# Row maxima of attention taken by halves of 512 keys, and a reordered prologue

### What does this kernel compute?

```python
qkv = x @ qkv_w.T + qkv_b
q, k, v = jnp.split(qkv, 3, axis=-1)            # 16 heads of 16 columns
scores = jnp.einsum('bhqd,bhkd->bhqk', q, k) / np.sqrt(HEAD_DIM)
attn = jax.nn.softmax(scores, axis=-1)
context = jnp.einsum('bhqk,bhkd->bhqd', attn, v)
x = _layernorm(x + context @ out_w.T + out_b)
x = _layernorm(x + _L0_ffn_ref(x, ...))         # 8 experts, top 2, and a shared one
```

### What was edited?

The row maxima of one rows turn are taken as two reductions of 512 columns, each signalled by its own matmul; each half of a PSUM buffer is given back on its own; per head one further operation of VectorE joins the two maxima of each query. In the prologue GpSimd clears q_r as well as k_r, ScalarE issues the three DMAs of the keys of head 0, and the DMAs of the rows of minus one come after the loads of head 1.

```diff
-        rmax = sb("rmax", [P, 2, NT])
+        rmax = sb("rmax", [P, 2, NT, NHALF])
+        smax = sb("smax", [P, 2, NT])
@@ sync
-            for r in range(RING):
-                sp.dma_start(k_r[KS:KM, r, :].bitcast(F32), minus[:, :]).then_inc(minus_in, 16)
...
-            load_high(0)
+            load(0, HIGH_ROWS, high_in, sides=(0,))
             load_high(1)
+            for r in range(RING):
+                sp.dma_start(k_r[KS:KM, r, :].bitcast(F32), minus[:, :]).then_inc(minus_in, 16)
             load_low(0)
@@ gpsimd
-            nc.gpsimd.memset(k_r[32:64, :, :].bitcast(F32), 0.0).then_inc(padded, 1)
-            nc.gpsimd.memset(k_r[96:128, :, :].bitcast(F32), 0.0).then_inc(padded, 1)
+            for ring in (q_r, k_r):
+                for base in (96, 32):
+                    nc.gpsimd.memset(ring[base:base + 32, :, :].bitcast(F32), 0.0).then_inc(padded, 1)
...
-                pool.wait_ge(rows_free, NT * (n + 1))
+                pool.wait_ge(max_done, n + 1)
@@ scalar, after the first four evacuations
+            act.wait_ge(lo_done, 4)
+            act.wait_ge(padded, 4)
+            for j, part in enumerate(PLACES[1]):
+                act.dma_start(k_r[HIGH_ROWS + 16 * j:HIGH_ROWS + 16 * j + 16, 0, :].bitcast(F32),
+                              parts[0:16, 1, part, :].bitcast(F32)).then_inc(high_in[0], 16)
             act.wait_ge(w1_in, 32)
             split_w(1)
@@ vector
-            for base in (32, 96):
-                nc.vector.memset(q_r[base:base + 32, :, :].bitcast(F32), 0.0).then_inc(padded, 1)
...
-                dve.wait_ge(rows_done, n * NT + qt + 1)
-                nc.vector.tensor_reduce(rmax[:, n % 2, qt:qt + 1], ps_rows[i % 2][:, :], AX.X,
-                                        ALU.max).then_inc(rows_free, 1)
+                for j in range(NHALF):
+                    dve.wait_ge(rows_done, NHALF * (n * NT + qt) + j + 1)
+                    nc.vector.tensor_reduce(rmax[:, n % 2, qt, j:j + 1], ps_rows[i % 2][:, j * MM_N:(j + 1) * MM_N],
+                                            AX.X, ALU.max).then_inc(rows_free, 1)
+                if qt == NT - 1:
+                    dve.wait_ge(rows_free, NHALF * NT * (n + 1))
+                    nc.vector.tensor_tensor(smax[:, n % 2, :], rmax[:, n % 2, :, 0], rmax[:, n % 2, :, 1], ALU.max
+                                            ).then_inc(max_done, 1)
@@ tensor
-            def free(i):
+            def free(i, j):
...
                 if t[0] == "rows":
-                    pe.wait_ge(rows_free, t[1] * NT + t[2] + 1)
+                    pe.wait_ge(rows_free, NHALF * (t[1] * NT + t[2]) + j + 1)
+                    return
+                if j and turns[i][0] == "rows":
                     return
...
-                if j == 0:
-                    if qt == 0:
-                        pe.wait_ge(high_in[n % RING], loaded(n))
-                    free(i)
+                if j == qt == 0:
+                    pe.wait_ge(high_in[n % RING], loaded(n))
+                free(i, j)
...
-                if j == NHALF - 1:
-                    mm.then_inc(rows_done, 1)
+                mm.then_inc(rows_done, 1)
```

More of the change, by code:

```diff
@@ L169, in attention @@
         rows_free = sem("rows_free")
+        max_done = sem("max_done")
         cols_done = sem("cols_done")
@@ L215, in _, with load @@
             sp.wait_ge(padded, 4)
-            for r in range(RING):
-                sp.dma_start(k_r[KS:KM, r, :].bitcast(F32), minus[:, :]).then_inc(minus_in, 16)
-            def load(n, base, landed):
+            def load(n, base, landed, sides=(0, 1)):
                 b, h = n // NH, n % NH
@@ L226, in load @@
                     sp.wait_ge(parts_done, tiles_split(b, 2 * hf + 1))
-                for side, ring in enumerate((q_r, k_r)):
+                for side in sides:
+                    ring = (q_r, k_r)[side]
                     for j, part in enumerate(PLACES[side]):
@@ L235, in load_high @@
                 if n >= RING:
-                    sp.wait_ge(rows_done, NT * (n - RING + 1))
+                    sp.wait_ge(rows_done, NHALF * NT * (n - RING + 1))
                 load(n, HIGH_ROWS, high_in)
@@ L345, in split_max @@
                 k = n % 2
-                nc.gpsimd.tensor_tensor(mparts[:, k, HI, :].bitcast(F32R), rmax[:, k, :],
+                nc.gpsimd.tensor_tensor(mparts[:, k, HI, :].bitcast(F32R), smax[:, k, :],
                                         zeros[:, 0:NT], ALU.add).then_inc(m_split, 1)
                 pool.wait_ge(m_split, 2 * n + 1)
-                nc.gpsimd.tensor_tensor(mparts[:, k, LO, :].bitcast(F32R), rmax[:, k, :], mparts[:, k, HI, :],
+                nc.gpsimd.tensor_tensor(mparts[:, k, LO, :].bitcast(F32R), smax[:, k, :], mparts[:, k, HI, :],
                                         ALU.subtract).then_inc(m_split, 1)
@@ L577, in misc @@
                 _, m, o, chunk = turns[i]
-                free(i)
+                free(i, NHALF - 1)
                 if o is not None:
```

### What did one profiled run look like?

How to read it: one execution, slowest core, us unless ns; L and a number is a source line. 1 busy time by engine, 2 the same in 40 slices (tenths; PEclk the granted TensorE clock), 3 DMA queues, 4 the chain that set the end, 5 groups by cost and what they waited for, 6 DMA issues and landing times. The chain is left out here.

```text
span 2421.8 us, 59470 instructions
## 1 busy us (share of the span) xinstructions
PE 2359.6 (97%) x19578; PEld 1462.5 (60%) x19578; DVE 1913.5 (79%) x3354; ACT 1660.0 (69%) x3450; POOL 865.4 (36%) x1160
## 2 busy tenths in 40 slices
PE   7999999999999999999999999898999999999997
PEld 4344344344344344344344333687999999999997
DVE  6788988988988988988988997587666666665576
ACT  3778878877877877878887888554555555555455
POOL 1321221221221221221221100334567777777455
PEclk8999999999999999999999999898999999999998
DMA  4444544554554555555544542675844444444565
GB/s 104 75 98 81 105 95 78 106 99 79 100 100 79 100 118 99 123 119 98 97 72 67 89 76 41 188 215 164 215 78 75 75 74 76 75 75 80 134 210 176
DMA packets 183906, 254.90 MB, mean 105 GB/s; under 512 B 49336, under 2 KB 143768, under 8 KB 183200
## 3 DMA queue, kind: packets, MB, share of 16 engines
q1 hardware_dynamic: 157520, 215.09, 41.1%
q0 software_dynamic: 26112, 36.23, 9.2%
HBM read 94.22 MB, written 70.16 MB: 68 GB/s over the span
## 5 line engine op out<-in xcount | busy, mean ns | idle before, releaser
L478 DVE TENSOR_REDUCE rmax<-ps_rows 128x1 f32<-128x1024 f32 x1024 | 1245.4, 1224 | 151.4 <-PE ps_rows L546 128.3
L435 ACT ACTIVATE probs<-ps_cols 128x512 f32<-128x512 f32 x2048 | 1113.5, 598 | 167.6 <-PE ps_cols L560 90.4
L546 PE MATMUL ps_rows<-k_r,q_r 64*128 64x512 f32 x2048 | 754.2, 449 | 4.9 <-DVE rmax L478 3.2
L560 PE MATMUL ps_cols<-q_r,k_r 64*128 64x512 f32 x2048 | 755.0, 448 | 0.0
L571 PE MATMUL ps_o<-probs,v_st 128*32 128x256 f32 x8192 | 655.0, 391 | 0.0
L560 PEld LDWEIGHTS ps_cols<-q_r,k_r 64*128 64x128 f32 x2048 | 305.4, 185 | 403.0 <-ACT probs L435 300.5
L346 POOL TENSOR_TENSOR mparts<-rmax,zeros 128x8 fp32r<-128x8 f32 x128 | 26.1, 204 | 1166.2 <-DVE rmax L478 1166.2
L571 PEld LDWEIGHTS ps_o<-probs,v_st 128*32 128x32 f32 x8192 | 161.3, 108 | 381.4 <-ACT probs L435 265.8
L546 PEld LDWEIGHTS ps_rows<-k_r,q_r 64*128 64x128 f32 x2048 | 305.3, 186 | 20.9 <-DVE rmax L478 17.8
L1126 POOL DMA_INDIRECT sums_rows<-ff_u_out,ff_sum_row x136 | 218.2, 1605 | 72.6 <-POOL ff_sum_row L1119 59.3
L1467 DVE TENSOR_TENSOR ff_hid<-ff_hid,ff_ps_u 128x352 f32<-128x352 f32 x200 | 104.1, 520 | 151.1 <-PE ff_ps_u L1624 150.9
(11 more groups left out here) (243 smaller groups left out, 3547.6 us busy)
## 6 DMA issues: line engine op xcount, KB each, us to landing
q_r<-parts SPq DMA_DIRECT2D x768, 64.0 KB, 2.3
k_r<-parts SPq DMA_DIRECT2D x768, 64.0 KB, 2.4
ff_s_in<-sums_rows SPq DMA_DIRECT2D x64, 256.0 KB, 2.9
sums_rows<-zeros SPq DMA_DIRECT2D x66, 128.0 KB, 2.1
ctx_d<-ctx_sb SPq DMA_DIRECT2D x8, 1024.0 KB, 5.1
ff_c_in<-ctx_d SPq DMA_DIRECT2D x64, 128.0 KB, 2.2
ff_x_in<-in_x SPq DMA_DIRECT2D x64, 128.0 KB, 2.2
x_rows<-ff_u_in SPq DMA_DIRECT2D x64, 128.0 KB, 2.0
```

The costliest lines, as they stand in the source:

```text
L435: nc.scalar.activation(probs[:, g % PROBS, j * MM_N:(j + 1) * MM_N], ps_cols[i % BANKS][:, :], ACT.Exp, scale=SCALE).then_inc(exp_done, 1)
L478: nc.vector.tensor_reduce(rmax[:, n % 2, qt:qt + 1], ps_rows[i % 2][:, :], AX.X, ALU.max).then_inc(rows_free, 1)
L546: mm = pe.matmul(ps_rows[i % 2][:, j * MM_N:(j + 1) * MM_N], q_r[HIGH_ROWS:HIGH_ROWS + KP, n % RING, qt * P:(qt + 1) * P], k_r[HIGH_ROWS:H ...
L560: pe.matmul(ps_cols[i % BANKS][:, :], k_r[0:KP, n % RING, kt * P:(kt + 1) * P], q_r[0:KP, n % RING, j * MM_N:(j + 1) * MM_N], start=True, ...
```

### How fast was the old version?

| what | value |
|---|---|
| median of three runs (lowest, highest) | 2421.15 us (2417.98, 2421.77) |
| the profiled execution, its own time | 2423.48 us |
| its span | 2421.8 us |
| PE, DVE, ACT, POOL busy, share of the span | 97%, 79%, 69%, 36% |
| same, of the stretch from 600 to 800 us: PE, DVE, ACT | 200.00, 179.20, 161.09 us of 200 |
| row maxima, 128x1024, 1024 of them | 1245.4 us busy, 1224 ns each |
| DVE idle before them | 151.4 us, 128.3 of it until PE's rows |
| start of the first row maximum after a misc turn to the same of the next head, without a chunk | 10.74 us (1441.99 to 1452.73) |
| same, with a chunk | 11.82 us (709.15 to 720.97) |
| first rows matmul, first cols matmul | at 26.83 us, at 46.52 us |
| last row maxima, of the last two heads' lead | to about 1502 us |

### What was expected?

Attention was taken as bound by TensorE's order, VectorE close behind; 2421.15 us less 10 us (heads without a chunk) and 4 us (prologue) gave 2407 us, 2399 to 2423 in 8 of 10 cases.

### Faster or slower?

About level: a run takes 0.49% less time than it did.

| | before | after |
|---|---|---|
| median of five runs (lowest, highest) | 2419.28 us (2417.98, 2421.77) | 2407.29 us (2405.33, 2412.48) |
| the profiled execution (span) | 2423.48 us (2421.8) | 2412.48 us (2410.8) |
| row maxima | 1024 of 1224 ns, 1245.4 us | 2048 of 683 ns, 1260.7 us |
| DVE idle before them | 151.4 us | 105.8 us |

The ratio after to before is 0.9951, 95% interval 0.9940 to 0.9963: 12.0 us faster, by the interval 9 to 14.5 us. The profiled execution of after was the slowest of its five, and that of before (2423.48 us) lies above the five runs in the first row; the two traces differ by 11.0 us.

The account below looks back on a forecast made before the run.

Parts of the forecast that it names:

- 10 us in the heads without a chunk: Attention, 40 heads without a chunk: 0.25 us kept of a 0.37 us TensorE wait in each, 10 us in all.
- 4 us in the prologue: Prologue and first 16 turns: earlier first projections and ScalarE's DMA issues together bring 4 us.
- The price of a half reduction: VectorE's row maxima: two halves take about 1.20 us a turn, still under TensorE's 1.24 us.
- The way to a slower kernel: Heads without a chunk: halves of 0.65 us make VectorE need 11.3 us, about 2440 us; slower by over 0.2%: chance 0.15.
- the fixed 0.07 us: VectorE's reduction of 1024 columns: 1.14 us holds some 0.07 us besides the columns at 0.94 ns each.
- What of the 0.37 us is kept: Heads without a chunk: VectorE needs 10.5 us of a 10.74 us head, so 0.25 us of the wait is kept.
- Why the wait goes: Misc turn of a head without a chunk: a half given back after some 0.6 us removes TensorE's 0.37 us wait.
- Heads with a chunk: The other 88 heads: VectorE is idle for 1.29 us after the chunk, so they gain nothing.
- 3.4 us: Prologue: the lead kept until the first rows matmul, with ScalarE's DMA issues overlapping SyncE's but delaying its value evacuations.
- The first projections: Prologue: x_lo waits for VectorE's clearing of q_r though x_hi is there at 7.31; 3 us come off.
- 1 us more: First 16 turns of attention, whose double buffering is tight: a further gain of 1 us.

### Why was the prediction right, and where a step was off?

The forecast was 2407 us, 14 us below a median of 2421.15, from two terms: 10 us in the heads without a chunk and 4 us in the prologue. Measured were 2407.29 us and 12.0 us (ratio 0.9951, interval 0.9940 to 0.9963) below runs of before whose median of five is 2419.28 us. That the time fits to 0.3 us is luck: the starting value was 1.9 us too high and the gain 2 us too large.

**The main cause.** In 40 of 128 heads no chunk of projections follows the maxima, and VectorE and TensorE are both nearly full. Before, TensorE waited 0.37 us in such a head, with its cols matmul at 1440.85 and its rows matmul at 1441.22, until VectorE had reduced a whole buffer of 1024 columns. With halves both start together (1432.96 and 1432.97), and the head takes 10.39 to 10.48 us instead of 10.74. With the halves alone, the prologue as before, the kernel took 2413.21 us, ratio 0.9967 (0.9955 to 0.9979); its trace gains 9.1 us between the heads 15 and 126, in just those heads, and loses 1.4 us before them. With the prologue alone it took 2418.61 us, ratio 0.9989 (0.9980 to 0.9998).

**The price of a half reduction** was put at 0.60 us from start to start, 1.20 us a turn against TensorE's 1.24. It is 0.598 us. The way to a slower kernel, 0.65 us a half, did not come. But the working behind the 0.60 does not hold: 1024 columns at 0.94 ns are 0.96 us, which leaves a fixed 0.18 us of the 1.14 us, not 0.07 us, and two halves would then take 1.32 us. Measured are 0.06 us fixed and 1.06 ns a column (1.14 us and 2 x 0.598 us), so the fixed 0.07 us was near and the price of a column too low. That the sum fitted was in part luck.

**What of the 0.37 us is kept** was put at 0.25 us, since VectorE would need 10.5 us of the head. The mean distance between heads fell from 10.745 to 10.493 us, 0.25 us. VectorE needs 10.40 us, a little less than forecast, and has at most 0.07 us idle left; a few longer heads make up the difference to the 0.26 to 0.35 us of an ordinary one. In the longest, 11.59 us, TensorE waited 1.06 us for maxima that were sent late.

**Why the wait goes** was told too simply. The forecast gave all of it to the half buffer returned early. With whole buffers returned, and VectorE still starting on the first half, the head took 10.62 us; with halves returned and VectorE starting late, 10.63 us. Each is worth some 0.12 us of the 10.74, and only both reach 10.4.

**Heads with a chunk** gain nothing, as forecast. In the traced run they even took 0.018 us more each (11.811, not 11.793 us), 1.5 us over 83 of them. With the halves alone they took 11.794 us and with the prologue alone 11.783 us. With both parts and only one early send moved they took 11.796 us, so it does not come with the change every time; the cause is open. With it the heads after head 15 brought 8.3 us, not 10.

**The prologue's 4 us was the step that failed.** Its own terms, 3.4 us and 1 us, add up to 4.4. Of it 1.6 us were there by the end of the first head and 1.4 us by head 15; the kernel with the new prologue alone had 1.1 and 1.2 us. The chain up to there, link by link:
- The first projections were to start 3 us earlier: x_lo, the low part of the input, came 3.1 us earlier, but the first load of head 0 only 2.6 us (1.8 to 3.7 us in six traces with this prologue).
- 3.4 us were to be left at the first rows matmul: it was 2.1 us. ScalarE's sending of the keys was thought to overlap SyncE's. From the first load to the first rows matmul it took 6.26 us, and with SyncE sending all of it again 5.70 us, so the second sender cost 0.6 us. The Trainium skill (DMA: Bandwidth & Descriptors, Issuing engines are not separate DMA queues) says that starting DMAs on several engines at once saves only the time to issue them. The trace agrees: the six issues were out after 2.2 us instead of 3.8 us. But even that saving did not reach TensorE, since SyncE's loads landed after 3.5 us instead of 2.3 us in the median.
- 1 us more was to come in the first 16 turns: it was 1.5 us, and the first cols matmul came 3.6 us earlier. This is the halves' doing: the stretch took 18.18 us with the halves alone, 19.70 us with the prologue alone and 19.69 us before.
- What was not in the sum at all: SyncE's queue. The maxima of head 1 go out behind a fixed row of 24 loads of 0.6 us each, at 54.43 us, only 2.85 us earlier than before. TensorE waited 1.60 us for them and then ran at its lower clock for about 4 us. With these maxima moved ahead of six loads the wait was gone and the first head ended at 59.65 us instead of 64.28 us, 3.6 us of it not explained by an earlier begin. In that kernel the gain shrank to 3.2 us by head 15, and its one run took 2407.44 us, no less than the change's median.

The total came out near although by the traces the prologue brought 2.6 us less and the heads 1.7 us less than forecast. The traces hold 9.74 us of attention where the forecast had 14, the runs 12.0 us; the difference lies within the scatter of the unchanged part after the attention (902 to 906 us in eight traces).

### What carries over to other kernels?

Splitting a reduction pays its fixed cost twice (here 0.06 us each), so look for the stretches where it removes a wait, and count what the engine has to spare: two halves took 1.20 us against the 1.24 us of a turn, and that was enough. An earlier start on one part of a buffer and an earlier return of that part are two separate gains, and may need each other.

Before counting an earlier start as gain, follow the DMA queue that feeds the same stretch: a fixed row of issues sets a floor, and the engine that arrives early waits and may lose its clock. In the traces here, reordering the row brought 3.2 to 3.6 us in that stretch, while sending from a second engine cost 0.6 us.

### What did the runs show of the hardware?

- Reductions from PSUM overlap: one of 512 columns lasts 0.68 us but the next starts after 0.598 us; one of 1024 lasts 1.22 us and the next can start after 1.14 us. Durations alone would have made two halves 0.14 us dearer than one whole; they cost 0.06 us more.
- When two engines issued 64 KB loads at the same time, the first six of SyncE landed after 3.5 us in the median instead of 2.3 us, and the six that TensorE waited for took 6.26 us from the first issue to their use instead of 5.70 us.
- In four kernels TensorE waited 1.60 to 1.97 us for the DMAs of head 1's maxima, until 56.3 to 60.0 us, and its granted clock behind that was 0.57 to 0.67 (mean from 58 to 62 us, from 62 to 66 us where the wait ended at 60.0); after waits of 1.39 and 1.41 us in two others it stayed at 1.00. What decides between them was not tested.
